# Conv, Nystrom attention and a small network in one kernel: network on four 64x64 tiles, setup inside the first block, residual stage in the second

### Which function is being tuned?

```python
def _L0_conv_ref(x, kernel, bias):            # 3x3, 8 groups of 16 channels, 32 images 16x16x128
    return lax.conv_general_dilated(x, kernel, (1, 1), 'SAME', ..., feature_group_count=8) + bias
...
    # attention: per image 8 heads of 16, 256 tokens, 64 landmarks
    attn2_inv = moore_penrose_pinv(attn2)     # 6 iterations
    out = attn1 @ attn2_inv @ (attn3 @ v)
    res = conv_general_dilated(v, res_kernel, ...)   # 33 taps along the tokens, one filter a head
    out = (out + res) @ w_out + b_out
...
    # network: for each token two positions (low and high nibble), 3 features of 40 are not zero
    for i in range(7):
        h = jnp.einsum('bspd,ed->bspe', h, W[i]) + b[i]
        if i < 6:
            h = jax.nn.relu(h)
    # rounded results are added as one-hot rows to columns 32:48 and 36:52
...
    x = x + _L0_conv_ref(_gn(x), ...)
    t = _to_tokens(x)
    t = t + _L1_attn_ref(_ln_t(t), ...)
    t = t + _L1_ffn_ref(_ln_t(t), ...)
```

### What was edited?

Three parts, made together. (1) The constants, weight loads and bias products move into the first block; its barrier goes, and semaphores (`s_made`, `s_scaled`) stand for it. x of unit u+4 is loaded at the end of step u, and the Toeplitz transfers are spread over the steps. (2) The residual products, their copies and the scale go from the end of the first block to the start of the last, in PSUM banks 4 to 7. (3) The network takes four 64x64 tiles: two positions on partition halves 0:64 and 64:128, 40 of 64 rows used, two matmuls a row half, in banks 7 and 6 (bank 6 is shared with the output projection).

```diff
-        with nc.Block() as block:            # setup block: loads, constants, bias products
-            ...
+            @block.sync
+            def _(eng):
+                load_x(eng, 0)
+                for dst, src in loads:
+                    eng.dma_start(dst, src, ...).then_inc(s_w, 16)
+                for u in range(1, XB):
+                    load_x(eng, u)
...
-                def toeplitz():
-                    for h in range(HEADS):   # all zeros, all diagonals, all reads, before x of unit 3
+                def toeplitz(u):
+                    if 0 <= u < HEADS // 2:
+                        for h in range(2 * u, 2 * u + 2):
+                            eng.dma_start(band[h]..., toep[:, 0:2, :, :]...).then_inc(s_band, 16)
+                    elif HEADS // 2 <= u < HEADS // 2 + HEADS:
+                        h = u - HEADS // 2
+                        eng.wait_ge(s_band, 16 * HEADS)
                         diagonal = bass.AP(band.tensor, h * TOK * RW, [[RW + 1, TOK], [1, RK]])
                         eng.dma_start(diagonal, res_k[h].partition_broadcast(TOK)).then_inc(s_band, 16)
+                    elif NU - 4 <= u < NU - 1:
+                        eng.wait_ge(s_band, 32 * HEADS)
+                        for h in range(HEADS)[3 * (u - NU + 4):3 * (u - NU + 4) + 3]:
+                            eng.dma_start(toep[:, h, :, :], band[h]...).then_inc(s_toep, 16)
...
-                toeplitz()
-                n_late = late_loads()
-                steps(eng, run)
+                def run_and_load(u, *rest):
+                    run(u, *rest)
+                    if XB <= u + FRONT + 1 < NU:
+                        load(u + FRONT + 1)
+                    toeplitz(u)
+                    return late_loads() if u == NU - 2 else 0
...
                 def conv(u, par, tap):
                     if tap == 0:
                         since(eng, s_pad, u)
+                        if u == 0:
+                            eng.wait_ge(s_scaled, 1)
...
+                def run_and_bias(u, *rest):      # TensorE; biases() waits for s_w and multiplies the biases
+                    run(u, *rest)
+                    if u == -FRONT:
+                        biases()
+                def run_and_scale(u, *rest):     # VectorE; weights() masks taps, copies biases, scales wqkv
+                    run(u, *rest)
+                    if u == -FRONT:
+                        weights()
...
-        usual = Plan(..., 26, (28, 29), [(30 + 2 * n, 31 + 2 * n) for n in range(LAYERS - 1)], (42, 43), 44, ..., (7, 7))
+        usual = Plan(..., 26, 28, (29, 30, 31, 32, 36, 37), 40, 44, ..., (7, 6))
-        last_but_one = Plan(..., 26, (28, 28), [(29 + n, 29 + n) for n in range(LAYERS - 1)], (35, 35), 39, ..., (7, 0))
+        last_but_one = Plan(..., 26, 28, (29, 30, 31, 32, 33, 34), 35, 39, ..., (7, 0))
-        at_end = Plan(..., 14, (15, 15), [(16 + n, 16 + n) for n in range(LAYERS - 1)], (22, 22), 23, ..., (1, 2))
+        at_end = Plan(..., 14, 15, (16, 17, 18, 19, 20, 21), 22, 23, ..., (1, 2))
...
-                def layer(g, half, n):
-                    dst = net_bank(g, half)[0:PACK * GE, 0:HALF * P]
-                    ...
-                        eng.wait_ge(s_hc[half], g * L + n)
-                        ins = eng.matmul(dst, fwm[:, n - 1, :], src[:, half, :], start=True, stop=True)
+                def layer(g, n):
+                    if n == 4 and plans[g].net_banks[1] == 6:
+                        eng.wait_ge(s_ty, g * 2 + 3)
+                    ...
+                        for half in range(2):
+                            eng.wait_ge(s_hc[half], g * (LAYERS - 1) + n)
+                    for row in range(2):
+                        r = slice(row * LM, (row + 1) * LM)
+                        w = fw0[r, :] if n == 0 else fwm[r, n - 1, :]
+                        src = ft if n == 0 else (ha, hb)[(n - 1) % 2]
+                        for b in range(2):
+                            ins = eng.matmul(net_bank(g, row)[b * LM:(b + 1) * LM, :], w, src[r, b, :], ...)
+                        ins.then_inc(s_h[row], 1)
...
-                def relu(g, half, n):
-                    nth(eng, s_h[half], g, LAYERS - 1, n)
-                    eng.activation(dst[0:PACK * GE, half, :], bank[...][0:PACK * GE, 0:HALF * P], ACT.Relu, ...)
+                def relu(g, n):
+                    for row in range(2):
+                        nth(eng, s_h[row], g, LAYERS - 1, n)
+                        eng.activation(dst[:, row, :], bank[plans[g].net_banks[row]][:, :], ACT.Relu, ...)
...
+                for h in range(HEADS):           # TensorE, last block
+                    residual(h)
+                    if h == 1:
+                        scale_by_row()
+                    if h == 4:
+                        scale_spread()
+                eng.wait_ge(s_gx, 5)
                 begin(0, range(4))
+                for a in range(2):
+                    eng.wait_ge(s_resd[a], HEADS)
```

More of the change, by code:

```diff
@@ L208, in load_x @@
             eng.dma_start(xs[:, u % XB, :, :], x_v[u]).then_inc(s_x[u % XB], 16)
-        with nc.Block() as block:
[L211 to L297, removed]
@@ L381, in at @@
             def at(s):
-                run(s, s % 2, *(0 <= s + ahead < NU for ahead in (FRONT, 2, 1, 0, -1)))
-            for s in range(-FRONT, NU):
-                at(s)
+                return run(s, s % 2, *(0 <= s + ahead < NU for ahead in (FRONT, 2, 1, 0, -1)))
+            return sum(at(s) or 0 for s in range(-FRONT, NU))
         with nc.Block() as block:
@@ L392, in load @@
                     load_x(eng, u)
-                def toeplitz():
-                    for h in range(HEADS):
[L397 to L401, removed]
+                def toeplitz(u):
+                    if 0 <= u < HEADS // 2:
+                        for h in range(2 * u, 2 * u + 2):
+                            eng.dma_start(band[h].rearrange("(b p) w -> p b w", p=P),
+                                          toep[:, 0:2, :, :].rearrange("p h b w -> p (h b w)")[:, 0:2 * RW]
+                                          .rearrange("p (b w) -> p b w", b=2)).then_inc(s_band, 16)
+                    elif HEADS // 2 <= u < HEADS // 2 + HEADS:
+                        h = u - HEADS // 2
+                        eng.wait_ge(s_band, 16 * HEADS)
@@ L409, in late_loads @@
                 def late_loads():
                     weights = [(wo[:, :], w_out), (fbl[:, :], ffn_b[LAYERS - 1, 2:3].partition_broadcast(P))]
-                    for pos in range(PACK):
-                        o = pos * GE
-                        weights += [(fw0[3 * pos:3 * pos + 2, o:o + GE], ffn_w[0, 0:2, :]),
-                                    (fw0[3 * pos + 2:3 * pos + 3, o:o + GE], ffn_w[0, 30:31, :]),
-                                    (fwm[o:o + GE, :, o:o + GE], ffn_w[1:LAYERS - 1].rearrange("l d e -> d l e")),
-                                    (fwl[o:o + GE, pos:pos + 1], ffn_w[LAYERS - 1, :, 2:3]),
+                    for half in range(2):
+                        o = half * LM
+                        weights += [(fw0[o:o + 2, 0:GE], ffn_w[0, 0:2, :]),
+                                    (fw0[o + 2:o + 3, 0:GE], ffn_w[0, 30:31, :]),
+                                    (fwm[o:o + GE, :, 0:GE], ffn_w[1:LAYERS - 1].rearrange("l d e -> d l e")),
+                                    (fwl[o:o + GE, half:half + 1], ffn_w[LAYERS - 1, :, 2:3]),
@@ L616, in run @@
                         attn3_by_token(u, 1)
-                def residual(h):
-                    for a in range(2):
-                        if h >= 2:
-                            eng.wait_ge(s_resd[a], h - 1)
-                        eng.matmul(res_bank(h, a)[:, :], toep[:, h, a, a * P:(a + 1) * P],
-                                   v_of_head(h, a), start=True, stop=False,
-                                   skip_group_check=True)
-                    low, high = slice(0, CT), slice(P - CT, P)
-                    for a, rows, cols in ((0, low, high), (1, high, low)):
-                        ins = eng.matmul(res_bank(h, a)[cols, :],
-                                         toep[rows, h, 1 - a, a * P + cols.start:a * P + cols.stop],
-                                         v_of_head(h, 1 - a, rows), start=False, stop=True,
-                                         skip_group_check=True)
-                        ins.then_inc(s_res, 1)
@@ L635, in scale, with biases @@
-                def scale():
-                    eng.wait_ge(s_gx, 1)
-                    eng.transpose(ps_w[0:1, 0:P], gmx[:, 0:1], ident[:, :])
-                    eng.transpose(ps_w[0:1, P:2 * P], gmx[:, 1:2], ident[:, :]).then_inc(s_gp, 1)
-                    eng.wait_ge(s_gx, 4)
-                    eng.matmul(ps_w[:, 2 * P:2 * P + 1], ones[0:1, :], gmx[0:1, 5:6], start=True, stop=True).then_inc(s_gp, 1)
-                steps(eng, run)
-                eng.wait_ge(s_toep, 16 * HEADS)
+                def biases():
```

(195 more changed lines are left out.)

146 lines of the change are left out of this document (67 added, 79 removed).

### What did one profiled run look like?

The page is one execution under the profiler, slowest core; times in us unless marked ns, Lnnn a source line. Parts: engine busy times, 40 slices in busy tenths (PEclk is TensorE's granted clock), DMA queues, the critical chain, the costliest instruction groups (busy, mean ns, idle before and its releaser), DMA issues. The chain is left out here.

```text
span 853.7 us, 35429 instructions
## 1 busy us (share of the span) xinstructions
PE 769.2 (90%) x15290; PEld 572.1 (67%) x15290; DVE 598.1 (70%) x2158; ACT 423.6 (50%) x937; POOL 290.8 (34%) x489
## 2 busy tenths in 40 slices
PE   2769989998999969799999999999999999999866
PEld 1436656666566643498897887877877877878642
DVE  4358878787788761478887696786876876966742
ACT  1235545555455542164546546455456466465343
POOL 2346664466555640100322223032032212222160
PEclk9989999999999999899999999999999999999697
DMA  5321111111111100201010020110110200100001
GB/s 163 88 70 62 42 39 40 50 60 47 39 40 51 41 26 14 69 10 40 16 40 3 16 65 3 39 41 5 52 27 15 53 16 15 40 3 15 26 2 50
DMA packets 50758, 32.66 MB, mean 38 GB/s; under 512 B 23468, under 2 KB 44460, under 8 KB 50604
## 3 DMA queue, kind: packets, MB, share of 16 engines
q1 hardware_dynamic: 50604, 30.41, 12.3%
HBM read 15.46 MB, written 15.21 MB: 36 GB/s over the span
## 5 line engine op out<-in xcount | busy, mean ns | idle before, releaser
L1170 PE MATMUL psum<-st 64*64 64x80 f32 x3072 | 123.4, 231 | 2.7 <-DVE st L1438 2.6
L1170 PE MATMUL psum<-dt,s2c 64*64 64x80 f32 x3072 | 124.2, 232 | 0.0
L1170 PEld LDWEIGHTS psum<-st 64*64 64x64 f32 x3072 | 111.3, 133 | 15.1 <-issue 9.1
L1170 PEld LDWEIGHTS psum<-dt,s2c 64*64 64x64 f32 x3072 | 111.3, 133 | 10.7 <-issue 5.7
L1357 ACT ACTIVATE s2c<-psum 128x256 f32<-128x256 f32 x192 | 71.4, 383 | 76.9 <-PE psum L1170 76.1
L1446 DVE SCALAR_TENSOR_TENSOR dt<-st,psum 128x256 f32<-128x256 f32 x192 | 79.5, 414 | 17.9 <-ACT s2c L1357 17.8
L478 PE MATMUL psum<-pad,wconv 64*64 64x256 f32 x1152 | 77.6, 406 | 2.3 <-issue 2.3
L1364 ACT ACTIVATE st<-psum 128x256 f32<-128x256 f32 x160 | 60.0, 385 | 32.4 <-PE psum L1170 30.0
L1464 DVE TENSOR_TENSOR st<-psum,et 128x64 f32<-128x64 f32 x160 | 34.6, 223 | 54.8 <-ACT st L1364 50.2
L1644 POOL TENSOR_TENSOR brs<-bve,mhalf 128x4 f32<-128x4 f32 x16 | 16.5, 1029 | 158.4 <-DVE bve L1513 158.4
L1371 ACT ACTIVATE e<-e 128x512 f32<-128x512 f32 x64 | 40.0, 626 | 51.4 <-DVE e L1478 51.4
(11 more groups left out here) (197 smaller groups left out, 1577.6 us busy)
## 6 DMA issues: line engine op xcount, KB each, us to landing
xs<-in_x SPq DMA_DIRECT2D x16, 256.0 KB, 3.0
q_dram<-qsb SPq DMA_DIRECT2D x16, 256.0 KB, 2.0
a_dram<-a_st SPq DMA_DIRECT2D x16, 256.0 KB, 2.2
aw<-a_dram SPq DMA_DIRECT2D x64, 64.0 KB, 2.4
b_q<-q_dram SPq DMA_DIRECT2D x16, 256.0 KB, 2.6
out<-fin SPq DMA_DIRECT2D x8, 512.0 KB, 3.2
band<-toep SPq DMA_DIRECT2D x8, 288.0 KB, 3.3
toep<-band SPq DMA_DIRECT2D x8, 256.0 KB, 4.0
```

Source lines behind the costliest of these rows:

```text
L1170: ins = eng.matmul(ps_p[q][r, i * SG:(i + 1) * SG], lhs[r, un, pr.start + i, 0:LM], rhs[r, un, pr.start + i, :], start=True, stop=True, sk ...
```

### How long did it take before?

| | |
|---|---|
| median of 3 runs | 860.84 us (855.6 to 861.83) |
| profiled execution, its own time | 855.65 us |
| its span | 853.7 us |
| PE busy | 769.2 us, 90% |
| DVE / ACT / POOL busy | 598.1 / 423.6 / 290.8 us |

### What was expected?

Bounds taken: a start chain of small steps, a late input transfer, the hand-over between blocks, and TensorE, 98% busy in the second block. Sum: 860.8 - 6.5 - 6.5 - 5.5 - 9 + 8 = 841 us, range 829 to 852.

### Did it help?

Faster: a run takes 2.9% less time than it did.

The changed kernel takes 834.23 us (median of 4, 832.76 to 839.86); the kernel before took 860.44 in the same comparison (855.6 to 861.83). The ratio is 0.9712, with a 95% interval from 0.9666 to 0.9758. The span of the profiled execution fell from 853.7 to 831.0 us, by 22.7; the medians are 26.2 apart because the executions of one kernel differ by several us. First the page of the changed kernel: busy times, then the strips of 40 slices (now 20.8 us each).

What follows compares the result with a forecast made beforehand.

Steps and rivals of the forecast that it cites:

- Start and x: First block: set-up beside the first normalisation chain saves 6.5 us; fourth x loaded ahead of Toeplitz and late-weight transfers, about 6.5.
- Hand-over: First residual to first pinv product: aw, barrier work and clears run beside residual work, scale wait hidden; about 5.5 us less.
- Network in the full stretch: Last block, six groups that run whole: four tiled matmuls a layer replace two; 1.5 us saved a group, 9 us.
- The saving that was forecast ahead of any loss: Network, per group: six layers save 3 us, two more transposes and eight more small products take 0.5 back.
- The term that was mis-sized: Network groups: two 512-column ReLUs in one 2.4 us ScalarE slot hold TensorE up at times, leaving 1.5 us saved a group.
- Tail: Last network: layers wait for both halves, 2.5 us instead of 1.58; group before loses some 2 us; 8 us longer together.
- The unfavourable case: Crowded ScalarE slots stall TensorE 3 us a group, sparse tail keeps its clock low: 866 us; within 1% 0.11, slower 0.04.

### Why was the prediction right in its time and wrong in its terms?

The change made the kernel 26 us faster (860.44 to 834.23 us), where 841 us was forecast. That the forecast held is partly luck: by the spans it counted 13 us for start and x that did not last and 4 us too little for the longer last network, and on the other side it missed 3.5 us of saving in the hand-over between the blocks and 17 in the networks ahead of the last. The main cause of the gain, and its largest saving, is TensorE's time for the network in the last block, where nothing else limits: one group of two units takes 55.7 us instead of 59.6, with TensorE busy for 54.8 of 56 us and 58.8 of 60; that is 24 us in all (21 in the profiled execution of the kernel with the network part alone), of which the longer last network takes 10 back. With the network part alone the kernel took 846.8 us against 858.9 for the kernel before beside it, and with everything but the network 845.9: 12 and 13 us, which add up to the whole within the noise.

- **Start and x, forecast -13 us together:** 6.5 for the set-up beside the first block, 6.5 for the input x of unit 3 (the fourth pair of images), loaded sooner. This is the step that failed. Its first half was right: the first convolution begins 7.3 us sooner (6.5 forecast), the stop of 7 us for x of unit 3 is gone, and at that unit the kernel is 16.8 us ahead. What failed was to take this as gain at the end. The first residual product starts at 323.45 us against 323.04: all is lost within the first block. The Toeplitz transfers that were moved out of x's way now run beside the units, whose steps take 18.7 us instead of 17.8; over twelve steps that is 11 us. The other 6 us are lost behind the last x: 1.3 of them are the barrier, which now stands ahead of the residual products instead of behind them, and the rest was not traced. TensorE stops for up to 3.6 us with "issue" as the reason, and its granted clock can then be at the lower of its two levels (1.2 and 2.4 GHz): it was 0.53 of full speed in the 5 us from 110, which hold the end of a stop of 3.3 us. Without the transfers of zeros and diagonals a step took 17.7 us, the residual stage began at 307.95, and the kernel took 823.2 us, 11 us less. That those transfers cost it is shown; how is argued. TensorE started again 2.2 to 2.5 us after a packet of the instruction queue in every stop of 1.7 us or more, and in the stops of over 3 us this packet came 0.75 to 1.3 us after the stop had begun. The Trainium skill (Runtime: NRT & Kernel Launch, section on instruction fetch mechanics) has each engine fetch its instructions by DMA in blocks and calls the cost mostly hidden. The packets fit such a block that came late, and in these stops it was not hidden; what held the packet up, no run shows.
- **Hand-over from the first to the last block, forecast -5.5.** From first residual to first pinv product it is 24.4 us instead of 31.1, -6.7. To that come 2.3 us up to the next group: before, the first products followed a stop of 5.3 us for a transfer, and 32 records of them took 2.40 us where they later take 1.32. This clock effect was not in the sum.
- **Network in the full stretch, forecast -9 for six groups.** The saving that was forecast ahead of any loss, 2.5 us a group, was nearly right. Over the full group from 553.7 us the twelve half layers before took 9.5 us on TensorE (0.74 to 0.84 each); over the full group from 537.2 the six whole layers after took 6.3 (with a few records of other products mixed in). Features and results took 1.7 us instead of 1.3. That is 2.8 us a group. The term that was mis-sized is the loss taken off it, 1 us a group for a ScalarE whose slots are crowded. In these groups TensorE never waited for them: ScalarE is busy for 33.9 of 56 us, and TensorE has products of other tiles between a layer and the next. The group gained 3.9 us instead of 1.5; about 1 us of it stands on none of the network's lines and stays open. From the first pinv product to the last network's features the block is 26.4 us shorter, 2.3 of them the slower clock at its start and 24 the network.
- **Tail, forecast +8:** 5.7 for the last network and 2 for the one before it. The last network is 10.0 us longer (20.0 to 30.0). The chain was right: a layer must wait for both ReLUs, 1.09 and 1.43 us, 2.5 in all. Missed in the likeliest case was the clock, which the forecast kept for its unfavourable one: TensorE is idle 8.6 us ahead of the features and 1.43 of every 3.42 us in the layers, and the records of a layer take 1.98 us. With extra products that kept it busy they took 1.09 and a layer followed every 2.52 us; of the 10 us, 6.4 are clock and 3.5 the chain. Before, the two halves overlapped at 1.58 us a layer and the clock rose after the first. In the network before the last, TensorE did wait for ReLUs, 1.4, 0.9 and 0.3 us. That network still came out 0.4 us shorter in this execution; with the network part alone it came out some 3 us longer, and there the granted clock was 0.50 for 15 us where it was so for some 7 in the changed kernel. So the forecast of +2 lies within what was seen.
- **The unfavourable case,** ScalarE holding up TensorE for 3 us a group, did not come in any full group; its other half, the clock, did, for 6.4 us.

By spans: +0.4 at the end of the first block, -6.7 hand-over, -2.3 first group, -19.8 up to group 7, -4.3 up to the last features, +10.0 tail: -22.7 us.

The Trainium skill (TensorEngine Tiling, section Overview) gives four independent 64x64 tiles and up to two times the speed where a dimension is at most 64. Here a layer gained a factor of about 1.5 (1.48 to 1.68 us before, 1.02 after). An estimate from columns gives the same: the packed form sent twice 384 columns through TensorE, and the four tiles together send 512 if they run beside each other. That they do, the trace shows: their four products of 512 columns take 1.02 us, and one 128x128 product of 512 columns in the residual stage takes 0.96 (1.92 for two).

### What carries over to other kernels?

Where one engine has no gaps, count only that engine's time and ask for evidence before taking anything off for a neighbour that is half idle. A lead won at the start is worth what is left of it at the next barrier: transfers moved out of one wait still have to run beside something, and a stop there can also cost a slower clock behind it. In a serial tail, overlapping halves can be worth more than fewer products, since they also leave TensorE less idle time; after the longer idle time its clock was lower here.

### What did the runs show of the hardware?

TensorE stopped with nothing but "issue" to wait for during or soon after stretches of busy DMA engines. A stop of 3.3 us began while they were at 0.70 over 5 us. One of 3.6 us began in 5 us with a mean of 0.37, when most of that traffic was over and a transfer in small pieces was still under way (33 KB, 5.8 us from issue to landing). With the band transfers left out the largest such stop was 2.1 us. In the fourteen stops of 1.7 us or more, over six kernels, TensorE started again 2.2 to 2.5 us after a packet of the instruction queue.

The clock after a stop differed: 0.50 in the 5 us after stops of 3.3 and 3.6 us in the changed kernel and 0.66 after one of 2.0 in the kernel before, but 1.00 after one of 3.2 with everything but the network changed and after one of 2.1 without the band transfers. The first four records of the residual stage, after the stop at the end of the block, took 3.50 us in one run and 1.96 in another. In the tail, after an idle time of 8.6 us and with 1.43 us of idle time between layers, eight records of a layer took 1.98 us to the end; with extra products in both places they took 1.09.
